# An edge network on one core: the first layer's products moved among those of the third, on alternating halves of TensorE

## The chip, the cores and the metric

One core of a Trainium2 chip runs the whole kernel. The metric is the device time of one execution in microseconds. Three runs of the kernel before are given, and one more execution was profiled.

## What is computed

One layer of a graph network: 12500 nodes and 400000 edges, 128 channels, the edges sorted by destination. Cut to what matters here:

```python
h = relu(layernorm(x))
msg_src = h @ w_src + b_src
msg_dst = h @ w_dst
message = msg_src[src] + msg_dst[dst]
rad = silu(silu(edge_attr_32 @ w1 + b1) @ w2 + b2) @ w3 + b3   # 32 -> 64 -> 64 -> 128
message = message * edge_weight * rad
message = message @ w_sep + b_sep        # split by head: alpha part, value part
score = einsum(smooth_leaky_relu(alpha), alpha_dot)            # 8 heads
att = softmax of score over the edges of one destination
x + segment_sum(value * att, dst) @ w_proj + b_proj
```

## The kernel before

**Stages.** The first 250 us or so make the rows of the nodes (msg_src, msg_dst) and, on DVE, POOL and SP, tables by *item*. An item is 256 edges (CE) with destinations in one block of 128 nodes. Among these tables are `ea_rows` (edge weights), `rel_rows` (destination within the block), and masks. SP stores them in `store_rows` (line 512), 13 times in all, between the stores of the nodes. Then comes the edge stage, which takes most of the time, and at the end a stage that divides by the sum, projects and adds x.

**The edge stage** works in *tiles* of two items: 512 edges, TE. There are 832 tiles, in groups of 16. The loops are written out: every engine has its own `step(g, j)` for tile t = 16 g + j, and `stream` (line 56) calls them one after the other. The engines meet by semaphores alone. So the order of the work on each engine is the order of the calls in its `step`.

PE's step (line 1302) has for tile t, in this order:

- four transposes of the gathered source rows `gath` into xT_ps (line 1308), on top of what dst_part has put there for the tile;
- `z1` of tile t+1 (line 1222): the first layer. `attr` holds the 32 attributes of 4 x 128 edges on its 128 partitions: two items, each with two rows of 128 edges. Two products of 128 columns, each with a [128, 128] weight that is zero but for two blocks, write z_ps;
- `aggregate` of tile t-28 (line 1259): four products with the one-hot matrix;
- every fourth tile `scores` (line 1272): four products with 32 output rows each, on four column groups of the array;
- steps of the softmax of the group before, spread over the tiles;
- a_ps = wa times msgT (line 1324); `z2` of t+1 (line 1230), the second layer; four products into v_ps (line 1329);
- `radial` of t+1 (line 1235): the third layer. The weights stand twice, on partitions 0 to 63 and 64 to 127, and each item's 256 edges are one product with 64 rows on its half of the array (`tile_position`), into its own bank of rad_ps;
- `dst_part` of t+1 (line 1246): four products that add the destination rows, by a one-hot `hotT`.

DVE's step (line 1133): msgT(t) = xT_ps * rads; `weigh` of t-27; `accumulate` of t-28; hotT of t+2; a softmax step; the second part of the smooth leaky relu (`sil`, line 1152); `scale_rad` of t+1 (line 1092), which makes rads = (rad_ps + b3) * ea_bc. ACT's step (line 1190): `first` of t+1 (h1 from z_ps), the copy of the values of t-1, silu of a_ps, `second` of t+1 (h2 from z_ps). POOL (line 1013) does nothing but four gathers of 128 rows each per tile; the gathers for tile t wait until the transposes of tile t-4 have freed their buffer. SP's step (line 983) issues the loads for tile t+3: attr after z1 of t-1, win (rows of two destination blocks) after dst_part of t-1, rel_bc, ea_bc, and the store of a finished tile.

**The order of the edges** of a tile is item-major everywhere: columns 256 i + 128 r + e, with item i, row r. So `ea_bc`, `rads`, `xT_ps`, `msgT` and the scores all have the two rows of item 0 first.

Names: s_z1, s_h2, s_rad, s_rads, s_xT, s_msg are the semaphores that count finished steps of these names.

## Time and profile before

| what | value |
| --- | --- |
| runs | 6434.4, 6415.81, 6412.7 us; median 6415.8 |
| the profiled execution | 6437.54 us, of which the span of the core is 6435.8 us |
| busy | PE 84%, PE's weight loads 64%, DVE 67%, ACT 33%, POOL 57% |
| mean granted clock of TensorE | 0.939 |
| matmul records | 33185; a float32 product makes two, one for each of its passes; a transpose and a product of dst_part make one |

"PE" is the matmul itself, "PEld" the load of its weights, "DVE" VectorE, "ACT" ScalarE, "POOL" GpSimd, "SPq" what SP's queue issues. In brackets behind a row of the timeline stands the idle time ahead of it and what ended it. "remote" means that the wait ended by a semaphore whose sender the profile did not find; "issue" that the engine waited for nothing that it shows. The start of a matmul is recorded, its end is modelled.

### The profile page before, as it was taken

The page shows a single profiled execution, that of the slowest core. Times are in us where ns is not written, and L with a number is a line of the kernel's source. Part 1 is how long each engine was busy: PE and PEld are TensorE (multiplying, and loading weights), DVE is VectorE, ACT ScalarE, POOL GpSimd, SP SyncE. Part 2 cuts the span into 40 slices and gives each one's busy share as a digit, 9 for nine tenths or more (in the row PEclk, how much of TensorE's full clock was granted, in tenths as well). Part 3 has the DMA queues.
Part 4 walks back from the last instruction along what each step waited for, and adds up shares of the span by engine and source line. Part 5 has one row for each costly group of instructions (what it writes and reads, how often), then busy time and mean ns, then how long its engine had stood idle before and what let it go on. Part 6 is the DMA issues. An engine that isn't in the chain of part 4 may idle for free. (4 is left out here: it accounts for less than half of the span.)

```text
span 6435.8 us, 116650 instructions
## 1 busy us (share of the span) xinstructions
PE 5384.9 (84%) x33185; PEld 4096.3 (64%) x33185; DVE 4284.9 (67%) x8642; ACT 2111.8 (33%) x4768; POOL 3690.3 (57%) x3491
## 2 busy tenths in 40 slices
PE   4578888888888888888888888888888888888885
PEld 3456666666666666666666666666666666666664
DVE  5446667666676666666666666676766666666677
ACT  2333333333333333333333333333333333333321
POOL 2355665665566565656655555666665656655524
PEclk8799999999999999999999999999999999999985
DMA  5555555565555655556555555565655555655544
GB/s 173 166 145 162 158 163 162 162 166 156 156 164 159 162 159 162 160 154 165 163 162 161 153 164 155 165 168 160 169 162 163 163 160 160 164 156 154 157 102 129
DMA packets 1076155, 1020.87 MB, mean 159 GB/s; under 512 B 188372, under 2 KB 911096, under 8 KB 1075199
## 3 DMA queue, kind: packets, MB, share of 16 engines
q1 hardware_dynamic: 945211, 774.42, 42.8%
q0 software_dynamic: 108784, 223.44, 13.7%
q10 hardware_dynamic: 21524, 15.49, 0.9%
q8 instruction: 281, 4.60, 0.3%
q14 instruction: 355, 2.91, 0.2%
HBM read 863.59 MB, written 152.34 MB: 158 GB/s over the span
## 5 line engine op out<-in xcount | busy, mean ns | idle before, releaser
L1022 POOL DMA_INDIRECT gath<-msg_src,idx x3328 | 3559.6, 1070 | 2410.8 <-issue 1036.3
L1169 ACT ACTIVATE h<-z_ps,b 128x256 f32<-128x256 f32 x832 | 394.6, 474 | 2623.7 <-PE z_ps L1227 1635.1
L1268 PE MATMUL rad_ps<-wval,hot 128*128 128x136 f32 x6656 | 1026.9, 301 | 181.9 <-DVE rads L1096 142.7
L1324 PE MATMUL a_ps<-msgT,wa 128*128 128x512 f32 x1664 | 930.1, 641 | 251.8 <-DVE msgT L1140 241.3
L1140 DVE TENSOR_TENSOR msgT<-xT_ps,rads 128x512 f32<-128x512 f32 x832 | 575.7, 692 | 779.4 <-remote 423.0
L1268 PEld LDWEIGHTS rad_ps<-wval,hot 128*128 128x128 f32 x6656 | 908.0, 205 | 246.7 <-DVE rads L1096 178.6
L1096 DVE SCALAR_TENSOR_TENSOR rads<-rad_ps,b,ea_bc 128x512 f32<-128x512 f32 x832 | 623.0, 749 | 599.8 <-PE rad_ps L1242 369.7
L1208 ACT ACTIVATE sil<-a_ps,ba 128x512 f32<-128x512 f32 x832 | 572.5, 688 | 1287.4 <-PE a_ps L1324 636.4
L1242 PE MATMUL rad_ps<-h,w 64*128 64x256 f32 x3328 | 609.1, 444 | 364.1 <-ACT h L1175 219.3
L1329 PEld LDWEIGHTS v_ps<-wv,msgT 128*128 128x128 f32 x6656 | 874.3, 193 | 56.5 <-issue 9.4
L1329 PE MATMUL v_ps<-wv,msgT 128*128 128x128 f32 x6656 | 888.6, 277 | 0.0
L1152 DVE SCALAR_TENSOR_TENSOR sil<-a_ps,sil 128x512 f32<-128x512 f32 x832 | 566.6, 681 | 226.3 <-ACT sil L1208 97.2
L1255 PEld LDWEIGHTS xT_ps<-hotT,win 128*128 128x128 f32 x3328 | 467.2, 197 | 291.2 <-issue 291.2
L1255 PE MATMUL xT_ps<-hotT,win 128*128 128x256 f32 x3328 | 644.9, 318 | 0.0
L1233 PEld LDWEIGHTS z_ps<-h,w 128*128 128x128 f32 x1664 | 312.5, 192 | 485.1 <-issue 477.4
L1324 PEld LDWEIGHTS a_ps<-msgT,wa 128*128 128x128 f32 x1664 | 257.7, 194 | 496.5 <-DVE msgT L1140 376.7
L1110 DVE TENSOR_TENSOR wval<-vals,wT 128x512 f32<-128x512 f32 x832 | 569.9, 685 | 0.0
L1104 DVE TENSOR_TENSOR hot<-iota_row,rel_tab 128x512 f32<-128x512 f32 x832 | 567.1, 682 | 0.0
L1242 PEld LDWEIGHTS rad_ps<-h,w 64*128 64x128 f32 x3328 | 259.5, 191 | 476.8 <-ACT h L1175 231.8
L1227 PE MATMUL z_ps<-attr,w 128*128 128x128 f32 x3328 | 541.4, 288 | 21.5 <-DMA attr<-in_edge_attr_t 21.5
L1233 PE MATMUL z_ps<-h,w 128*128 128x256 f32 x1664 | 508.4, 387 | 52.6 <-issue 47.9
L1308 PE MATMUL xT_ps<-ident,gath 128*128 128x128 f32 x3328 | 531.3, 285 | 0.0
(227 smaller groups left out, 5132.4 us busy)
## 6 DMA issues: line engine op xcount, KB each, us to landing
win<-msg_dst SPq DMA_DIRECT2D x1664, 128.0 KB
ea_bc<-ea_rows SPq DMA_DIRECT2D x832, 256.0 KB
sums<-run SPq DMA_DIRECT2D x832, 136.0 KB
rel_bc<-rel_rows SPq DMA_DIRECT2D x832, 128.0 KB
attr<-in_edge_attr_t SPq DMA_DIRECT2D x1664, 32.0 KB
gath<-msg_src,idx POOLq DMA_INDIRECT x3328
msg_dst<-dst_parts SPq DMA_DIRECT2D x98, 128.0 KB, 1.9
pen_g<-pen_rows SPq DMA_DIRECT2D x208, 32.1 KB
```

The lines of the kernel that those rows point to most:

```text
L1022: pool.indirect_dma_start(gath[:, u, s], None, msg_src, bass.IndirectOffsetOnAxis(ap=idx[:, j // 8, at:at + 1], axis=0)).then_inc(s_gath[u ...
L1096: dve.scalar_tensor_tensor(rads[:, j % 2].rearrange("p (i e) -> p i e", i=2), rad_ps[:, :, 0:CE], b3[:, :], ea_bc[:, j % U].rearrange("p ( ...
L1104: dve.tensor_tensor(hot[:, u], iota_row[:, :].unsqueeze(1).broadcast_to((P, SUB, P)), rel_tab[:, bass.ds(SUB * a, SUB)].unsqueeze(2).broad ...
L1110: dve.tensor_tensor(wval[:, u, :, :, 0:AH], vals[:, bass.ds(G * (g % 2) + j, 1)].rearrange("p o s (h k) -> p (o s) h k", h=H), wT[:, :, at ...
L1140: dve.tensor_tensor(msgT[:, q], xT_ps[:, :], rads[:, q], ALU.mult).then_inc(s_msg, 1)
L1208: act.activation(sil[:, j % 8], a_ps[:, :], ACT.Silu, bias=ba[:, :]).then_inc(s_sil, 1)
L1233: pe.matmul(z_ps[:, 0:CE], lhsT=w2[:, :], rhs=h1[:, j % 2], start=True, stop=True).then_inc(s_z2, 1)
L1242: last = pe.matmul(rad_ps[:, i, 0:CE], lhsT=w3[rows, :], rhs=h2[rows, j % 2], start=True, stop=True, tile_position=(FC * i, 0))
L1255: last = pe.matmul(xT_ps[:, cols], lhsT=win[:, j % U, i, n], rhs=hotT[:, j % 2, cols], start=(i == 0 and n == 0), stop=False, skip_group_c ...
L1268: last = pe.matmul(rad_ps[:, i, CE:CE + AW], lhsT=hot[:, j % 2, s], rhs=wval[:, j % 2, s].rearrange("p h k -> p (h k)"), start=(r == 0), s ...
L1324: pe.matmul(a_ps[:, :], lhsT=wa[:, :], rhs=msgT[:, q], start=True, stop=True).then_inc(s_a, 1)
L1329: last = pe.matmul(v_ps[:, s * P:(s + 1) * P], lhsT=msgT[:, q, s * P:(s + 1) * P], rhs=wv[:, :], start=True, stop=True)
```

## The change

Four things are changed together.

1. **z1.** w1 is [128, 128] now: for each item's 64 partitions two blocks, row r to output columns 64 r to 64 r + 63. z1 is two products with 64 rows, one per item, on one half of the array each, with 128 columns and all 128 outputs. h1 and h2 so have row r on the partitions of half r, and items side by side. z1 counts s_z1 twice per tile; its second product waits for the first.
2. **radial.** Four products of 128 columns in place of two of 256: for each item the row of half 1, then that of half 0, into the bank of the row. `radial` of tile t+1 begins with z1's first product of tile t+2 (half 0) and ends with its second (half 1). z1 is no longer called behind the transposes. The order of halves is 0, 1, 0, 1, 0, 1.
3. **Half-major edges.** xT_ps, ea_bc, rads and msgT have row 0 of both items first, then row 1 (columns 256 r + 128 i + e). dst_part writes two runs of 128 columns 256 apart; transposes and v use `half_major`; `ea_rows` is stored by two DMAs per chunk, and counts 96 for 80.
4. **Scores.** The softmax still wants item-major edges, so each group of scores is eight products of 256 columns, in place of four of 512: one item for all four tiles, then the other.

```diff
-        w1 = sb("w1", [P, 2, P])
+        w1 = sb("w1", [P, P])
...
-                        loads.append((w1[RAD * (2 * i + r):RAD * (2 * i + r + 1), r, cols], fc_w1))
+                        loads.append((w1[RAD * (2 * i + r):RAD * (2 * i + r + 1), FC * r:FC * (r + 1)], fc_w1))
...
+                ea_by_half = ea_rows.rearrange("(t i) e -> t (i e)", i=2).rearrange("t (r i e) -> t i r e", r=2, i=2)
...
-                    sp.dma_start(ea_rows[rows, :], ea_g[:, u]).then_inc(s_out[u], 16)
+                    for r in range(2):
+                        sp.dma_start(ea_by_half[P // 2 * k:P // 2 * (k + 1), :, r], ea_g[:, u, P * r:P * (r + 1)]).then_inc(s_out[u], 16)
...
+            def half_major(s):
+
+                at = P * (2 * (s % 2) + s // 2)
+                return slice(at, at + P)
+
+            def of_item(v, i):
+                return v.rearrange("p (r i e) -> p i r e", r=2, i=2)[:, i]
...
-                    need(sp, s_z1, t - U + 1)
+                    need(sp, s_z1, 2 * (t - U + 1))
...
-                    dve.scalar_tensor_tensor(rads[:, j % 2].rearrange("p (i e) -> p i e", i=2), rad_ps[:, :, 0:CE], b3[:, :],
-                                             ea_bc[:, j % U].rearrange("p (i e) -> p i e", i=2), ALU.add, ALU.mult).then_inc(s_rads, 1)
+                    dve.scalar_tensor_tensor(rads[:, j % 2].rearrange("p (r e) -> p r e", r=2), rad_ps[:, :, 0:CE], b3[:, :],
+                                             ea_bc[:, j % U].rearrange("p (r e) -> p r e", r=2), ALU.add, ALU.mult).then_inc(s_rads, 1)
...
-                    act.wait_ge(s_z1, t + 1)
+                    act.wait_ge(s_z1, 2 * t + 2)
...
-                def z1(g, j):
+                def z1(g, j, i):
                     t = G * g + j
-                    pe.wait_ge(s_attr[j % U], 32 * (4 * g + j // U) + 32)
-                    need(pe, s_h2, t)
-                    for r in range(2):
-                        last = pe.matmul(z_ps[:, r * P:(r + 1) * P], lhsT=w1[:, r], rhs=attr[:, j % U], start=True, stop=True)
-                    last.then_inc(s_z1, 1)
+                    rows = slice(FC * i, FC * (i + 1))
+                    if i == 0:
+                        pe.wait_ge(s_attr[j % U], 32 * (4 * g + j // U) + 32)
+                        need(pe, s_h2, t)
+                    else:
+                        pe.wait_ge(s_z1, 2 * t + 1)
+                    pe.matmul(z_ps[:, i * P:(i + 1) * P], lhsT=w1[rows, :], rhs=attr[rows, j % U], start=True, stop=True,
+                                     tile_position=(FC * i, 0)).then_inc(s_z1, 1)
...
                 def radial(g, j):
                     t = G * g + j
+                    ahead = there(t + 1)
                     pe.wait_ge(s_h2, t + 1)
+                    if ahead:
+                        z1(*later(g, j, 1), 0)
                     need(pe, s_rads, t)
                     need(pe, s_run, 2 * (t - LAG))
                     for i in range(2):
-                        rows = slice(FC * i, FC * (i + 1))
-                        last = pe.matmul(rad_ps[:, i, 0:CE], lhsT=w3[rows, :], rhs=h2[rows, j % 2], start=True, stop=True,
-                                         tile_position=(FC * i, 0))
+                        for r in (1, 0):
+                            rows = slice(FC * r, FC * (r + 1))
+                            last = pe.matmul(rad_ps[:, r, i * P:(i + 1) * P], lhsT=w3[rows, :], rhs=h2[rows, j % 2, i * P:(i + 1) * P],
+                                             start=True, stop=True, tile_position=(FC * r, 0))
                     last.then_inc(s_rad, 1)
+                    if ahead:
+                        z1(*later(g, j, 1), 1)
...
-                            last = pe.matmul(xT_ps[:, cols], lhsT=win[:, j % U, i, n], rhs=hotT[:, j % 2, cols],
+                            last = pe.matmul(of_item(xT_ps[:, :], i), lhsT=win[:, j % U, i, n], rhs=hotT[:, j % 2, cols].rearrange("p (r e) -> p r e", r=2),
                                              start=(i == 0 and n == 0), stop=False, skip_group_check=True)
...
-                    for a in range(4):
-                        last = pe.matmul(sc_ps[32 * a:32 * a + 32, :], lhsT=adot[:, w], rhs=sil[:, (4 * w + a) % 8], start=(w == 0), stop=(w == 3),
-                                         tile_position=(0, 32 * a), skip_group_check=True)
+                    for half in range(2):
+                        cols = slice(CE * half, CE * (half + 1))
+                        for a in range(4):
+                            last = pe.matmul(sc_ps[32 * a:32 * a + 32, cols].rearrange("p (r e) -> p r e", r=2), lhsT=adot[:, w], rhs=of_item(sil[:, (4 * w + a) % 8], half),
+                                             start=(w == 0 and half == 0), stop=(w == 3), tile_position=(0, 32 * a), skip_group_check=True)
...
-                            last = pe.matmul(xT_ps[:, s * P:(s + 1) * P], lhsT=gath[:, j % U, s], rhs=ident[:, :], is_transpose=True,
+                            last = pe.matmul(xT_ps[:, half_major(s)], lhsT=gath[:, j % U, s], rhs=ident[:, :], is_transpose=True,
                                              start=False, stop=True, skip_group_check=True)
                         last.then_inc(s_xT, 1)
-                        if there(t + 1):
-                            z1(*later(g, j, 1))
...
-                            last = pe.matmul(v_ps[:, s * P:(s + 1) * P], lhsT=msgT[:, q, s * P:(s + 1) * P], rhs=wv[:, :], start=True, stop=True)
+                            last = pe.matmul(v_ps[:, s * P:(s + 1) * P], lhsT=msgT[:, q, half_major(s)], rhs=wv[:, :], start=True, stop=True)
```

## Rows read from the trace of the kernel before

**Rows 1.** The page, section 1: busy us (share of the span) xinstructions.

```profile
PE 5384.9 (84%) x33185; PEld 4096.3 (64%) x33185; DVE 4284.9 (67%) x8642; ACT 2111.8 (33%) x4768; POOL 3690.3 (57%) x3491
```

**Rows 2.** Windows of the edge stage: length, busy (x) by engine, PEclk, DMA share, GB/s.

```profile
1000.00:2000.00 1000.00, 866.44 (x5423) 660.72 (x5422) 676.21 (x1310) 338.69 (x745) 600.61 (x559) 0.96 0.59 161
...
5000.00:6000.00 1000.00, 857.95 (x5351) 653.73 (x5350) 667.90 (x1289) 335.33 (x737) 590.94 (x553) 0.95 0.58 159
```

**Rows 3.** Waits from 1000 to 6000 us: us in total, times, longest.

```profile
ACT h L1169 <- PE z_ps L1227: 1360.7, 456, 4.0
...
POOL gath L1022 <- PE xT_ps L1308: 830.3, 356, 7.2
...
DVE msgT L1140 <- remote: 364.7, 182, 2.7
PEld a_ps L1324 <- DVE msgT L1140: 305.1, 306, 1.9
POOL gath L1022 <- remote: 301.7, 169, 2.6
DVE rads L1096 <- PE rad_ps L1242: 298.6, 329, 3.5
...
DVE msgT L1140 <- PE xT_ps L1308: 268.0, 298, 1.8
...
DVE rads L1096 <- remote: 154.8, 70, 4.9
```

**Rows 4.** Timeline of one tile: start us, us, engine, line, operation, idle before.

```profile
3029.72 1.36 POOL L1022 DMA_INDIRECT gath<-msg_src,idx  x1 [1.69 <-PE xT_ps L1308]
...
3030.68 0.59 PE L1233 MATMUL z_ps<-h,w 128*128 128x256 f32 x2
...
3031.11 1.05 PE L1329 MATMUL v_ps<-wv,msgT 128*128 128x128 f32 x8
...
3032.09 0.70 PE L1242 MATMUL rad_ps<-h,w 64*128 64x256 f32 x4
...
3032.72 0.74 PE L1255 MATMUL xT_ps<-hotT,win 128*128 128x256 f32 x4
3033.09 0.74 DVE L1096 SCALAR_TENSOR_TENSOR rads<-rad_ps,b,ea_bc 128x512 f32<-128x512 f32 x1
...
3033.30 0.60 PE L1308 MATMUL xT_ps<-ident,gath 128*128 128x128 f32 x4
...
3033.74 0.61 PE L1227 MATMUL z_ps<-attr,w 128*128 128x128 f32 x4
3033.89 0.95 POOL L1022 DMA_INDIRECT gath<-msg_src,idx  x1 [0.30 <-issue]
...
3034.18 1.09 PE L1268 MATMUL rad_ps<-wval,hot 128*128 128x136 f32 x8
...
3035.81 0.69 DVE L1140 TENSOR_TENSOR msgT<-xT_ps,rads 128x512 f32<-128x512 f32 x1 [1.98 <-remote]
...
3036.56 1.13 PE L1324 MATMUL a_ps<-msgT,wa 128*128 128x512 f32 x2 [1.28 <-DVE msgT L1140]
3036.56 1.36 POOL L1022 DMA_INDIRECT gath<-msg_src,idx  x1 [1.73 <-remote]
```

**Rows 5.** Line 1242 from 1000 to 6000 us: ns min/median/max, first and last start.

```profile
L1242 PE MATMUL rad_ps<-h,w x2800: 376/480/793, 1000.3 to 5997.0; 64*128 64x256 f32 x187
```

**Rows 6.** Timeline, PE's scores of four tiles and the product behind them.

```profile
3022.61 1.06 PE L1278 MATMUL sc_ps<-sil,adot 128*32 128x512 f32 x8
...
3023.60 1.12 PE L1324 MATMUL a_ps<-msgT,wa 128*128 128x512 f32 x2
```

**Rows 7.** Groups from 1000 to 6000 us: busy us, mean ns, idle before.

```profile
L1227 PE MATMUL z_ps<-attr,w 128*128 128x128 f32 x2800 | 454.1, 287 | 0.0
```

**Rows 8.** The store of `ea_rows`, then SP's longest wait from 50 to 260 us.

```profile
L516 SPq DMA_DIRECT2D ea_rows<-ea_g x13: 425/440/502, 103.2 to 234.8; - x13
...
SPq L508 <- DVE src_out L673: 45.0, 26, 24.0
```

More of the change, by code:

```diff
@@ L538, in _ @@
                 sp.wait_ge(s_line, 48)
-                sp.wait_ge(s_out[0], 80 * ((NK + 1) // 2) + 16)
-                sp.wait_ge(s_out[1], 80 * (NK // 2))
+                sp.wait_ge(s_out[0], 96 * ((NK + 1) // 2) + 16)
+                sp.wait_ge(s_out[1], 96 * (NK // 2))
                 for j in range(S):
@@ L555, in gather_rows @@
                     need(pool, s_row, RS * (k - 1))
-                    need(pool, s_out[u], 80 * (k // 2))
+                    need(pool, s_out[u], 96 * (k // 2))
                     pool.sem_inc(s_go, 1)
@@ L682, in item_steps @@
                     d = drow[:, u, 1:CE + 1]
-                    need(dve, s_out[u], 80 * (k // 2))
+                    need(dve, s_out[u], 96 * (k // 2))
                     need(dve, s_turn, k - 1)
@@ L711, in indices @@
                     dve.wait_ge(s_turn, k + 1)
-                    need(dve, s_out[u], 80 * (k // 2))
+                    need(dve, s_out[u], 96 * (k // 2))
                     dve.tensor_copy(idx_t[:, u].rearrange("p (i r) -> p i r", r=2),
@@ L1333, in step @@
                             dst_part(*later(g, j, 1))
-                z1(0, 0)
+                z1(0, 0, 0)
+                z1(0, 0, 1)
                 z2(0, 0)
```

## The prediction

> **What bounds the kernel now.** I read the page first. PE is busy for 84% of the span, more than any other engine [rows 1]. That looks like a kernel bound by TensorE. The five windows of 1000 us between 1000 and 6000 (the first and the last stand there) have a granted clock of 0.96 and 0.95, and 866 and 858 us of PE, and say that the edge stage is uniform, so one price per tile times 832 tiles will do [rows 2]. Then I read who waits for whom, in 5000 us that hold 700 tiles [rows 3]. a_ps waits for DVE's msgT in 306 of the 700 tiles, so in the other 394 (56%) PE itself is late. msgT waits for the transposes, and so does POOL with its next four gathers (356 + 169 = 525 times). So there is also a ring: transposes, POOL's four gathers, next transposes.
>
> The timeline of one tile shows the odd part of this ring [rows 4]. The transposes end at 3033.90 (3033.30 + 0.60), and rads ends at 3033.83. Yet msgT starts at 3035.81, and POOL's next gather at 3036.56 names the same late release. PE's own rows run on: the z1 products and the aggregation are issued meanwhile. What came late was the news of the transposes' end, 1.9 us late, and about 1.0 us after the fourth gather ended (3033.89 + 0.95 = 3034.84). I take this tile for the pattern: news of PE's results is late while POOL's fourth gather runs, and for about 1 us after. The waits that the profile puts down to nothing on the core ("remote") are the plain cases of it: msgT 182 times, 364.7 us, and rads, for radial's result, 70 times, 154.8 us, 2.2 us each [rows 3]. From one first gather to the next it is 6.84 us in this tile (3029.72 to 3036.56), of which gathers and their gaps take 5.12. So many tiles go by gathers plus late news, not by PE's sum of work.
>
> **The change, part by part.** I cost PE's stretch from radial to the destination products.
>
> Before: radial to dst_part is 0.63 us (3032.09 to 3032.72), transposes to z1 0.44, z1 to aggregation 0.44 (3033.74 to 3034.18), 1.07 for radial and z1 together [rows 4]. Inside radial the two halves already overlap: two passes of 256 columns take 0.21 us each when alone (z2 to v, 3030.68 to 3031.11, is 0.43 for two), so four in a row would be 0.86. A first pass is recorded with 480 ns and a second with 376 [rows 5], so 0.10 us is the cold weight load. 0.63 - 0.10 - 0.43 leaves 0.10 us behind it, which I read as the change back to the whole array.
>
> After: a pass of 128 columns is 0.11 (z1, four in 0.44). The first z1 product has its result when its two passes are out: 0.61 for four passes less two of 0.11 is 0.39, plus 0.10 cold, so 0.49 us after the start. The last product now waits for that result on PE's own queue. From msgT's end to a_ps is 0.06 (3036.50 to 3036.56) [rows 4], so it begins at 0.55, pays 0.10 cold and 0.22 for its passes, and 0.10 to leave the halves: 0.97. So dst_part and the transposes come 0.34 us later than before (0.97 for 0.63), radial's result 0.22 us later (0.10 + 6 x 0.11 + 0.16 = 0.92 for 0.70), but the aggregation 0.10 us sooner (0.97 for 1.07).
>
> The Trainium skill, TensorEngine Tiling (Array Packing), Key Properties, has tiles work independently, and its Gotcha 1 bars two row tiles from one PSUM bank at a time. Both z1 products write z_ps, so the wait between them is what that gotcha asks for. By the independence alone, with no wait, the stretch would be 0.10 + 6 x 0.11 + 0.10 = 0.86; the rows of before show the overlap in radial, but no wait within it.
>
> **Term 1, later transposes.** Where the news is held until the gathers are over, 0.34 us more disappears: the tile above has 1.9 us of room. Where msgT waits for PE's work alone it counts in full. 298 waits on the transposes average 0.9 us [rows 3], and I cannot split them by cause; bounds are none and all 298 of 700. I take a quarter of the tiles, 208 x 0.34 = +71 us (bounds 0 and 354 x 0.34 = 120).
>
> **Term 2, PE waits for its own news.** Before, no PE instruction waits for a PE result in this stage, so late news of PE never stopped PE. Now everything behind the last product (dst_part, transposes, aggregation, scores, a_ps) stands behind it. rads <- remote shows how often radial's news, due 0.2 us after the new one, is plainly held: 70 of 700 tiles, 83 of 832. Before, msgT came 0.75 (rads) after the release; now 0.06 + 0.32 + 0.10 + 0.58 (dst_part, 3032.72 to 3033.30) + 0.60 (transposes) = 1.66. That is 0.9 us more, 83 x 0.9 = +75 us. Bounds: 0, if the news is always in time; and 399 of 700 tiles (all in which rads waits for radial at all [rows 3]), 474 x 0.9 = +427. I take the low count because most of the 329 short waits may be radial's plain length.
>
> **Term 3, PE's sum.** 0.10 us sooner for aggregation and a_ps, worth it where PE is late for a_ps: 56% of 832 is 466, -47 us. Bounds: 0, and -83 for all tiles.
>
> **Term 4, scores.** Eight records in 0.99 us (3022.61 to a_ps at 3023.60), two rounds of four overlapping products [rows 6]. Now four rounds of half the length: the same columns, 0.86, with two more starts. No row shows such short ones. Bounds -0.05 and +0.15 us per group of four tiles; I take +0.05, 208 x 0.05 = +10.
>
> **Term 5, what costs nothing.** z1 for the tile after next needs its attributes about 1.1 us sooner; z1 has no idle time ahead of it in 2800 records [rows 7], and its transfer was issued three tiles ahead, about 20 us. If that cover went, PE would stand at the first product. h1 starts sooner, and ACT waits 1360.7 us there anyway [rows 3]. Strided operands of transposes, dst_part and v keep their counts and columns; the nearest rows show no price for a stride, so 0 to 0.05 us a tile, taken as 0. The 13 more stores of the ahead-of-time rows are 13 x 0.44 = 5.7 us on SP's queue, which waits 45.0 us for rows of nodes there [rows 8]: +1 (bounds 0 and 12, for the smaller packets). SP's other waits only change their counts.
>
> Sum: 71 + 75 - 47 + 10 + 1 = +110 us on the profiled run of 6437.5, so 6548. The median of the runs shown is 6415.8, 22 lower; from it the forecast is **6526 us**.
>
> **The rivals.** *Faster:* PE's work is the bound after all, and the wait is always met. Then radial and z1 take 0.86 for 1.07, 0.21 us a tile: 466 x 0.21 = 98, so 6318; over all tiles 175, so 6241. For: 84% busy and 394 tiles with a late PE. Against: transposes come later in every reading, and they feed both msgT and POOL. Decided by whether the wait on the first product is met within 0.5 us. 0.27.
>
> *No change:* gathers and held news set the pace (6.84 us in the tile shown), and 0.34 us more ahead of the transposes vanishes in 1.9. 6416. For: 525 waits of POOL. Against: this pace times 832 is 5691 us, and the stage takes longer, so other tiles carry time. 0.17.
>
> *Much slower:* the first product's news is late in most tiles in which radial's is waited for. 427 in place of 75: 6415.8 + 71 + 427 - 47 + 11 = 6878. It decides if PE's idle time ahead of the last product is over 0.9 us in half of the tiles. 0.11.
>
> *It doesn't do what it says:* the short products don't overlap, since each has weights of its own to load. 12 passes x 0.11 + 0.20 = 1.52 for 1.07: +0.45 in 466 tiles, 210, and 0.89 for dst_part in 208, 185: 6811. The overlap in [rows 5] speaks against it. 0.05.
>
> *The forecast,* moderately slower by the sum: 0.40.
>
> **How the numbers follow.** This measurement can tell about 0.3%, 19 us. Faster by more: 0.28 (the first rival and a trace of the forecast's low side). Within: 0.17. Slower: 0.55. The likeliest case alone spans 6440 (term 2 at nothing) to 6650 (terms 1 and 4 at their ends, and twice term 2). The range, with both signs in it, is 6310 to 6700: it takes in the first rival's price for 56% of the tiles, and leaves out its all-tiles form and the two dear cases.
>
> **What the profile will show.** Right: radial and z1 as one group, dst_part some 0.97 us behind its start; a new wait "PE z_ps <- PE z_ps" or "remote", in about a tenth of the tiles longer than 1 us; transposes ending later against the release; POOL waiting longer for xT_ps. Wrong: dst_part at 0.86 or less in nearly all tiles and no idle ahead of the last product (the first rival); a gap between first gathers unchanged at 6.8 with the later transposes (no change); idle ahead of the last product in half of the tiles (much slower). The forecast falls if news of PE's results in the changed kernel is in time in the middle of POOL's gathers.

## The result: 4% slower, and the profile after

The changed kernel takes 6685.3 us (median of 9 runs, 6671.9 to 6709.2), the kernel before 6428.2 us (10 runs): a ratio of 1.040, 95% interval 1.038 to 1.043. That is 257 us more, where the prediction had 110. The profiled execution took 6684.14 us, its span 6682.4.

The page, section 1, of the changed kernel:

```profile
PE 5439.9 (81%) x38177; PEld 4291.3 (64%) x38177; DVE 4279.6 (64%) x8642; ACT 2115.5 (32%) x4768; POOL 3698.2 (55%) x3491
```

PE works 55 us more than in [rows 1], and stands still for the rest, 192 us, of the 247 us by which the span grew. So the question is above all what PE waits for. Two windows of the edge stage, to be read beside [rows 2]:

```profile
1000.00:2000.00 1000.00, 838.41 (x6047) 659.86 (x6045) 655.03 (x1272) 325.45 (x718) 581.35 (x540) 0.96 0.57 156
...
5000.00:6000.00 1000.00, 843.24 (x6079) 663.25 (x6077) 653.31 (x1268) 330.11 (x725) 583.96 (x543) 0.96 0.57 156
```

The granted clock is nearly what it was: a mean of 0.96 from 1000 to 6000 us in both, and 0.933 for 0.939 over the whole. The groups of PE's instructions from 1000 to 6000 us show what it waits for: busy us and mean ns of one, and behind the second bar the idle time ahead and what ended it. First the kernel before:

```profile
L1268 PE MATMUL rad_ps<-wval,hot 128*128 128x136 f32 x5596 | 844.7, 297 | 137.5 <-DVE rads L1096 123.9 <-issue 8.7
L1324 PE MATMUL a_ps<-msgT,wa 128*128 128x512 f32 x1398 | 778.9, 639 | 196.3 <-DVE msgT L1140 194.0 <-issue 1.3
...
L1242 PE MATMUL rad_ps<-h,w 64*128 64x256 f32 x2800 | 511.3, 443 | 307.5 <-ACT h L1175 182.2 <-issue 112.7 <-DVE run L1130 12.5
...
L1233 PE MATMUL z_ps<-h,w 128*128 128x256 f32 x1398 | 424.4, 385 | 32.2 <-issue 28.1 <-ACT h L1169 1.9
```

and the changed one (line 1288 is the aggregation, 1344 a_ps, 1241 the first layer, 1260 radial):

```profile
L1288 PE MATMUL rad_ps<-wval,hot 128*128 128x136 f32 x5377 | 843.1, 303 | 544.6 <-DVE rads L1107 452.6 <-issue 89.7
L1344 PE MATMUL a_ps<-msgT,wa 128*128 128x512 f32 x1344 | 777.9, 662 | 67.6 <-DVE msgT L1151 61.8 <-issue 4.9
L1241 PE MATMUL z_ps<-attr,w 64*128 64x128 f32 x2692 | 620.8, 311 | 197.6 <-remote 66.1 <-ACT h L1186 60.5 <-issue 36.5
L1260 PE MATMUL rad_ps<-h,w 64*128 64x128 f32 x5384 | 562.3, 284 | 0.0
...
L1247 PE MATMUL z_ps<-h,w 128*128 128x256 f32 x1344 | 414.0, 391 | 0.0
```

The 5000 us hold 700 tiles before and 673 after (2800 and 2692 records, four a tile): 7.14 and 7.43 us a tile. Divided by the tiles, idle time of PE goes

| ahead of | before, us a tile | after |
| --- | --- | --- |
| the aggregation | 0.20 | 0.81 |
| a_ps | 0.28 | 0.10 |
| radial (after: the first layer, ahead of it and between its products) | 0.44 | 0.29 |
| the second layer | 0.05 | 0 |
| all | 0.96 | 1.20 |

So 0.24 us a tile are new idle time, and 0.05 a longer sum of work (4190.3 for 4326.5 us busy in all). Over 832 tiles that is 0.29 x 832 = 241 us, nearly all of the 257. One wait has grown beyond the rest: the aggregation's for rads. It was not a term of the prediction. But others have shrunk, and experiment 10 will show that most of this growth comes with a part of the change that costs nothing. The waits of the same stretch:

```profile
ACT h L1180 <- remote: 991.2, 326, 4.3
POOL gath L1033 <- PE xT_ps L1330: 932.8, 387, 7.1
DVE rads L1107 <- remote: 603.3, 241, 4.1
...
DVE rads L1107 <- PE rad_ps L1260: 475.7, 373, 2.9
...
DVE msgT L1151 <- remote: 166.6, 160, 3.2
...
PE z_ps L1241 <- remote: 66.1, 27, 3.2
...
PE z_ps L1241 <- PE z_ps L1241: 32.7, 72, 1.1
```

Beside [rows 3]: radial's news, plainly late for rads in 70 tiles before, is so in 241. The news of the transposes, late for msgT 182 times, still is 160 times, but costs 166.6 us for 364.7. Set beside POOL's gathers, these late starts show one pattern. Of the 241 of rads, 228 come when a row of gathers has ended, with a median of 1.0 us after its end. Before it is 64 of 70, with a median of 1.1 us, and for msgT all 182, with 1.0 us. The timeline shows a tile whose first product's news is held, and one where it is in time:

```profile
3005.68 0.37 PE L1241 MATMUL z_ps<-attr,w 64*128 64x128 f32 x1
...
3005.97 0.64 PE L1260 MATMUL rad_ps<-h,w 64*128 64x128 f32 x7
3006.68 0.95 POOL L1033 DMA_INDIRECT gath<-msg_src,idx  x1 [0.30 <-issue]
...
3008.76 0.79 PE L1241 MATMUL z_ps<-attr,w 64*128 64x128 f32 x2 [2.14 <-remote]
3008.83 0.75 DVE L1107 SCALAR_TENSOR_TENSOR rads<-rad_ps,b,ea_bc 128x512 f32<-128x512 f32 x1 [2.68 <-remote]
...
3009.48 1.22 PE L1275 MATMUL xT_ps<-hotT,win 128*128 128x256 f32 x4
...
3023.09 0.37 PE L1241 MATMUL z_ps<-attr,w 64*128 64x128 f32 x1
...
3023.75 0.27 PE L1260 MATMUL rad_ps<-h,w 64*128 64x128 f32 x1
...
3024.05 0.74 PE L1275 MATMUL xT_ps<-hotT,win 128*128 128x256 f32 x4
...
3024.62 0.60 PE L1330 MATMUL xT_ps<-ident,gath 128*128 128x128 f32 x4
...
3025.20 0.75 DVE L1107 SCALAR_TENSOR_TENSOR rads<-rad_ps,b,ea_bc 128x512 f32<-128x512 f32 x1 [1.02 <-PE rad_ps L1260]
3026.00 1.19 PE L1288 MATMUL rad_ps<-wval,hot 128*128 128x136 f32 x8 [0.78 <-issue]
```

In the first, the product of 3005.68 is over within half a microsecond, but the one that waits for it, and rads, which waits for radial, both start at 3008.8, 1.1 to 1.2 us after the last gather ended (3007.63). In the second, dst_part follows 0.96 us after the first product (forecast 0.97). Radial's last pass ends at about 3024.02 (3023.75 + 0.27). Rads starts 1.2 us later, and the aggregation, right behind the transposes on PE, waits for rads (3025.95). Before, the first layer's 0.44 us stood between the two.

### The profile page after: what moved, and what is told of

It is laid out like the page before. It is cut to its first block and busy times, and to the rows that moved or that the text cites. A ratio compares the mean times of both kernels' runs of the same rounds, so it can differ in the third digit from the quotient of the medians.

```text
span 6682.4 us, 126619 instructions
## 1 busy us (share of the span) xinstructions
PE 5439.9 (81%) x38177; PEld 4291.3 (64%) x38177; DVE 4279.6 (64%) x8642; ACT 2115.5 (32%) x4768; POOL 3698.2 (55%) x3491
## 5 line engine op out<-in xcount | busy, mean ns | idle before, releaser
L1288 PE MATMUL rad_ps<-wval,hot 128*128 128x136 f32 x6656 | 1067.4, 308 | 661.2 <-DVE rads L1107 526.9
L1344 PE MATMUL a_ps<-msgT,wa 128*128 128x512 f32 x1664 | 972.7, 668 | 129.2 <-DVE msgT L1151 122.4
L1241 PE MATMUL z_ps<-attr,w 64*128 64x128 f32 x3328 | 772.3, 313 | 268.9 <-remote 97.5
L1349 PEld LDWEIGHTS v_ps<-wv,msgT 128*128 128x128 f32 x6656 | 903.2, 197 | 49.3 <-issue 0.5
L1241 PEld LDWEIGHTS z_ps<-attr,w 64*128 64x128 f32 x3328 | 503.4, 189 | 404.0 <-remote 104.9
L1260 PE MATMUL rad_ps<-h,w 64*128 64x128 f32 x6656 | 699.8, 285 | 0.0
L1247 PEld LDWEIGHTS z_ps<-h,w 128*128 128x128 f32 x1664 | 334.0, 201 | 435.1 <-issue 433.5
L1260 PEld LDWEIGHTS rad_ps<-h,w 64*128 64x128 f32 x6656 | 561.0, 190 | 0.1
```

Source lines behind the costliest of these rows:

```text
L1241: pe.matmul(z_ps[:, i * P:(i + 1) * P], lhsT=w1[rows, :], rhs=attr[rows, j % U], start=True, stop=True, tile_position=(FC * i, 0)).then_in ...
L1247: pe.matmul(z_ps[:, 0:CE], lhsT=w2[:, :], rhs=h1[:, j % 2], start=True, stop=True).then_inc(s_z2, 1)
L1260: last = pe.matmul(rad_ps[:, r, i * P:(i + 1) * P], lhsT=w3[rows, :], rhs=h2[rows, j % 2, i * P:(i + 1) * P], start=True, stop=True, tile_ ...
L1288: last = pe.matmul(rad_ps[:, i, CE:CE + AW], lhsT=hot[:, j % 2, s], rhs=wval[:, j % 2, s].rearrange("p h k -> p (h k)"), start=(r == 0), s ...
L1344: pe.matmul(a_ps[:, :], lhsT=wa[:, :], rhs=msgT[:, q], start=True, stop=True).then_inc(s_a, 1)
L1349: last = pe.matmul(v_ps[:, s * P:(s + 1) * P], lhsT=msgT[:, q, half_major(s)], rhs=wv[:, :], start=True, stop=True)
```

## The experiments

The kernel before was timed beside each group of experiments, on the same chip: 6422.5 us for experiments 1 to 4, 6315.0 for 5 to 8, 6438.3 for 9 to 12, 6446.6 for 13 to 16 and 6436.9 for 17 and 18. Ratios are to that one, with their 95% intervals, and across groups only ratios are compared. The medians divided by each other differ from these ratios by up to 0.3%.

### Where the loss sits: the parts of the change

**1. The first layer on the full array, ahead of radial, with no wait of its own** (all else as changed).

```diff
+ w1 zero-padded per item, [P, 2, P]
+ def z1(g, j): for i in range(2): pe.matmul(z_ps[:, i * P:(i + 1) * P], lhsT=w1[:, i], rhs=attr[:, j % U], ...)
+ radial: z1 of t + 2, both products; then the four short products
```

> The changed kernel, but z1's two products use the whole array again (weights padded with zeros), both stand ahead of radial's four short products, and PE does not wait for its own result. The destination products stay late: about 0.1 cold + 0.44 for z1 + 0.63 for radial, some 1.07 us after the start, later than the 0.97 of the changed kernel. Theory A (PE's wait for its own late news makes the loss): 6430 to 6510 us, and radial's products run straight into dst_part in nearly all tiles. Theory B (the order makes it: radial's result and the transposes come later, and the aggregation then waits for rads): no gain against the changed kernel, 6650 to 6750 us, with the aggregation waiting for rads for some 450 us in 5000.

6695.7 us, 1.043 (1.037 to 1.048): as slow as the change, as theory B had it. Of PE's idle time:

```profile
L1283 PE MATMUL rad_ps<-wval,hot 128*128 128x136 f32 x5368 | 826.9, 300 | 539.8 <-DVE rads L1107 519.9 <-issue 18.4
```

The aggregation waits as long for rads, 0.80 us a tile (672 tiles) for 0.81. But this isn't a clean test of PE's wait for its own result. With that wait gone, PE's idle time did fall, from 1.20 to 1.06 us a tile, and the two products on the full array put as much back: PE is busy for 6.38 us a tile in place of 6.23. So the run shows that the loss stays without that wait, and not that the wait had no price.

**2. The first layer back in its old place** (full array; half-major edges, short radial products and halved scores stay).

```diff
- radial: z1 of t + 2 among the products
+ step: z1 of t + 1 behind the transposes, as before
```

> The changed kernel, but z1 on the whole array and back behind the transposes, with no wait of PE for itself. Radial keeps its four short products, the edges stay half-major, scores stay in halves. Both theories A and B: as the kernel before, 6410 to 6450 us. If it is 6480 us or more, a part of the loss lies in the half-major layout, the short products or the scores, and in neither theory.

6500.4 us, 1.012 (1.008 to 1.015). Both theories gave 6410 to 6450, so a part of the loss is in neither: it lies in the edge order, the short radial products or the halved scores.

**3. The kernel before with an own wait alone:**

```diff
  def dst_part(g, j):
+     pe.wait_ge(s_rad, t + 1)
```

> The kernel before with one thing added: dst_part waits for radial's result (PE's own news) of the same tile. Were news always in time, dst_part would start at about 0.70 + 0.06 in place of 0.63 us after radial, which is 0.13 us in each tile. Theory A: late news stops PE, as in the changed kernel; 6550 to 6800 us, stretches from radial to dst_part of over 1.5 us in more than a tenth of the tiles. Theory B: only the 0.13 us, 6430 to 6530 us.

6568.5 us, 1.020 (1.015 to 1.026), in the range for late news that stops PE. Idle ahead of dst_part was 0.0; now

```profile
L1256 PE MATMUL xT_ps<-hotT,win 128*128 128x256 f32 x2728 | 538.1, 322 | 268.6 <-PE rad_ps L1242 124.8 <-remote 113.3
```

and the aggregation's 137.5 is 0.0. A wait of PE for its own result does cost in the kernel before, some 130 us by the ratio; part of it takes the place of the aggregation's.

**4. The kernel before with scores in halves:**

```diff
- for a in range(4): pe.matmul(sc_ps[32 * a:32 * a + 32, :], ..., rhs=sil[:, (4 * w + a) % 8])
+ for half in range(2):
+     for a in range(4): pe.matmul(sc_ps[32 * a:32 * a + 32, cols], ..., rhs=sil[:, (4 * w + a) % 8, cols])
```

> The kernel before, with the scores as eight products of 256 columns in place of four of 512 (edges stay item-major). Both theories: within 10 us of the kernel before, 6410 to 6440 us. A third one, that the sixteen short records cost PE what they cost in starts (up to 0.2 us per group of four tiles on the way to a_ps), gives 6450 to 6480 us.

6580.4 us, 1.024 (1.020 to 1.028), above all that was expected: the surprise of the study, for a part that I had priced at 10 us.

**9. The changed kernel with whole scores, and 10. the same with the first layer in its old place** (full array).

```diff
- for half in range(2): for a in range(4): 256 columns each
+ for a in range(4): 512 columns, out and rhs with axes i, r exchanged
```

> The changed kernel with the scores as four products of 512 columns again (read in item order from the half-major tile by the access pattern). If the loss of split scores adds to the rest (2.4% alone in the kernel before): 1.5 to 2% above the kernel before. If the order of z1 and radial makes the whole loss under late news: 3.5 to 4.3% above it, as the changed kernel.

> Half-major edges and four short radial products, z1 on the whole array in its old place, scores whole: what is left of the change without the move and without the split. If the split is what cost 1.2% with z1 in its old place: from 1% below to 0.3% above the kernel before, like the kernel before with short products (0.5% below). If the half-major layout costs: 1% above.

Experiment 9: 6605.7 us, 1.023 (1.018 to 1.029), between the two ranges expected and nearer to the first. Experiment 10: 6399.7 us, 0.994 (0.991 to 0.997), faster than both kernels. With experiment 2 these give a table:

| | first layer in its old place | moved, as two short products |
| --- | --- | --- |
| scores whole | 0.994 | 1.023 |
| scores halved | 1.012 | 1.040 |

Half-major edges and short radial products gain 0.6%. Halving the scores costs 1.7 to 1.8 points in either column, moving the first layer 2.9 in either row; they add up.

What the move does is read from experiments 10 and 9, which differ by it alone. The aggregation in the one and in the other, and late news of radial in experiment 10:

```profile
L1280 PE MATMUL rad_ps<-wval,hot 128*128 128x136 f32 x5632 | 856.2, 296 | 467.7 <-DVE rads L1107 434.9 <-issue 29.6
```

```profile
L1288 PE MATMUL rad_ps<-wval,hot 128*128 128x136 f32 x5424 | 854.8, 304 | 557.9 <-DVE rads L1107 464.2 <-issue 90.9
```

```profile
DVE rads L1107 <- remote: 592.4, 246, 4.0
```

Experiment 10 is faster than the kernel before, and yet its aggregation waits 0.66 us a tile for rads (before: 0.20), and radial's news is late 246 times (before: 70, changed: 241). So most of what the changed kernel shows beyond the kernel before, late news of radial and the wait for rads, comes with the short radial products and the edge order, and there it is paid back: idle time ahead of radial is 0.14 us a tile for 0.44, and ahead of a_ps 0.14 for 0.28. The move itself, from experiment 10 (704 tiles) to 9 (678):

| us a tile | 10 | 9 |
| --- | --- | --- |
| idle ahead of the aggregation | 0.66 | 0.82 |
| idle ahead of a_ps | 0.14 | 0.08 |
| idle ahead of radial (9: the first layer, ahead of it and between its products) | 0.14 | 0.22 |
| idle ahead of the second layer | 0.01 | 0 |
| PE busy | 6.15 | 6.25 |

Of the 0.22, 0.15 (99.5 us) is PE's wait for its own result, in 106 tiles. That PE is busy longer isn't the first layer's doing: in the list of groups the products that both kernels share (all but the first and third layer's) add up to 5.79 us a tile in experiment 9 and 5.66 in 10, and the granted clock of the stretch is 0.96 and 0.98.

**8. Short radial products in the kernel before:**

```diff
+ for r in range(2):
+     for i in range(2): pe.matmul(rad_ps[:, i, r * P:(r + 1) * P], lhsT=w3[rows, :], rhs=h2[rows, j % 2, r * P:(r + 1) * P], ...)
```

> The kernel before with radial as four products of 128 columns alternating on the halves, z1 and all else as they were. Theories A and B: no difference, 6400 to 6440 us. Theory C (radial's news is later with more and shorter products): 6470 to 6520 us, most of what the changed kernel with z1 in its old place lost, with rads starting over 1.6 us after radial in place of 1.3.

6286.5 us, 0.995 (0.992 to 0.999), a little better than both theories' "no difference". Late news of radial and the wait for it are here too (rads waits for "remote" 169 times, 408.4 us), but not the loss: other waits of PE fall.

```profile
L1269 PE MATMUL rad_ps<-wval,hot 128*128 128x136 f32 x5720 | 863.3, 295 | 340.8 <-DVE rads L1096 305.8 <-issue 29.5
...
L1243 PE MATMUL rad_ps<-h,w 64*128 64x128 f32 x5720 | 517.1, 300 | 87.9 <-issue 44.2 <-ACT h L1175 42.0 <-DVE run L1130 1.5
```

**What halved scores do.** Not what their name says. The scores of one group in the changed kernel, beside [rows 6]:

```profile
3041.00 1.07 PE L1300 MATMUL sc_ps<-sil,adot 128*32 128x256 f32 x16
3042.00 1.13 PE L1344 MATMUL a_ps<-msgT,wa 128*128 128x512 f32 x2
```

1.00 us for 0.99: the products cost nothing more. The loss is in waits elsewhere on PE. Of experiment 4 (to be read beside 182.2 us, 52 times, in the kernel before):

```profile
PE rad_ps L1242 <- ACT h L1175: 313.8, 89, 6.1
```

of experiment 10, and of experiment 2, which differs from it by halved scores alone:

```profile
PE rad_ps L1254 <- ACT h L1186: 34.5, 10, 6.2
```

```profile
PE rad_ps L1254 <- ACT h L1186: 126.4, 38, 6.0
```

With the first layer moved it is the same: idle time that ended by this wait is 15.5 us, 4 times, in experiment 9, and 60.5 us, 21 times, in the changed kernel. What such a wait is, the timeline of experiment 4 shows:

```profile
3029.60 0.59 PE L1233 MATMUL z_ps<-h,w 128*128 128x256 f32 x2
...
3030.03 1.05 PE L1331 MATMUL v_ps<-wv,msgT 128*128 128x128 f32 x8
...
3032.07 1.19 POOL L1022 DMA_INDIRECT gath<-msg_src,idx  x1 [0.30 <-issue]
3034.33 0.69 ACT L1208 ACTIVATE sil<-a_ps,ba 128x512 f32<-128x512 f32 x1 [5.42 <-remote]
3034.92 0.47 ACT L1175 ACTIVATE h<-z_ps,b 128x256 f32<-128x256 f32 x1
...
3035.44 0.70 PE L1242 MATMUL rad_ps<-h,w 64*128 64x256 f32 x4 [4.35 <-ACT h L1175]
```

a_ps and z2 were out by 3030.2. ACT hears of them at 3034.33, 1.07 us after the last gather of the row ended (3033.26), and PE, through h2, with it. It is the same held news as in [rows 4], only longer and on a result for which PE has nothing else to do. Here the row of four gathers began at 3027.91, ahead of a_ps and the second layer, and so took in the news of both. Halving the scores makes this meeting more frequent; why it does so, by which shift in the order of the two engines, I could not show.

### Where the loss comes from: the gathers

**5. and 6. Before and after without the gathers** (all of gath holds one constant). **7. Before with the same bytes by one plain transfer a tile on SP's queue. 11. and 12. Before and after with two of the four gathers.**

```diff
- for s in range(SUB): pool.indirect_dma_start(gath[:, u, s], None, msg_src, idx...).then_inc(s_gath[u], 16)
+ pool.sem_inc(s_gath[u], 64)                                          # 5, 6
+ sp.dma_start(gath[:, u], msg_src[first:first + TE, :]...)            # 7
+ for s in range(2): ...                                               # 11, 12
```

Experiments 5, 6, 7, 11 and 12 leave out the gathering of all or half of the rows, so their output is another one; they measure time only.

> The kernel before without its gathers in the edge stage: gath is filled once with a constant and POOL only counts; every other instruction stays. Theory A (news of PE's results is late because of the gathers): news in time in nearly all tiles, no 'remote' waits for PE's results, and PE's own sum is the pace: about 0.97 + 0.43 + 0.98 + 0.63 + 0.58 + 0.44 + 0.44 + 0.92 + 0.25 = 5.6 to 5.9 us a tile, 5150 to 5400 us in all. Rival (the other loads, or PE itself, make news late): late news stays, 5800 us or more.

> The changed kernel without its gathers, in the same way. Theory A: with news in time the change is what its sum says for PE, 0.10 us a tile less: 40 to 120 us below the kernel before without gathers. Theory B (the order costs, whatever the news): 100 to 250 us above it.

> The kernel before with the same bytes loaded for gath by one plain transfer per tile from SP's queue (rows in order, so other values), and no gather on POOL. If it is the traffic into SBUF that delays news of PE's results: 6200 to 6450 us and late news as before. If it is POOL's gathers (its descriptors): news in time, 5200 to 5600 us.

> The kernel before with two of its four gathers per tile (the other half of gath is a constant). POOL's round takes about 2.6 in place of 5.1 us. Theory A: late news only around the two gathers, 5240 to 5600 us, with about half of radial's and the transposes' news late or less.

> The changed kernel with two of its four gathers per tile. Theory A, in which the loss comes with late news alone: between the 9 us of no gathers and the 257 us of four, 20 to 130 us above the kernel before with two gathers. Theory B: 150 us or more above it.

| gathers a tile | before | after | the change |
| --- | --- | --- | --- |
| four | 6428.2, ratio 1 | 6685.3, 1.040 | +257 |
| two | 5251.0, 0.814 (0.811 to 0.817) | 5295.1, 0.821 (0.818 to 0.824) | +44 |
| none | 5240.5, 0.829 (0.823 to 0.834) | 5249.6, 0.830 (0.825 to 0.836) | +9 |
| plain transfers | 5445.6, 0.862 (0.856 to 0.868) | | |

A window of experiment 5, and the whole of what its counterpart, experiment 6, shows of PE's waits (1000 to 5000 us):

```profile
1000.00:2000.00 1000.00, 1000.00 (x6761) 779.67 (x6760) 841.56 (x1635) 419.20 (x927) 0.00 (x0) 1.00 0.56 154
```

```profile
PE rad_ps L1288 <- DVE rads L1107: 7.5, 42, 0.2
```

Without gathers PE hardly ever stands, its granted clock is 1.00, and no news of it is late. Two gathers a tile leave 5251.0 us, also without one "remote" wait. So the 17 to 19% that four cost are not in proportion to their number. Whether the row of four does it, or four a tile however they are spaced, these runs don't tell apart. Nor is it the bytes: plain transfers keep the clock at 0.99 to 1.00 and cost 205 us, without one "remote" wait. And the change costs 0.2% without gathers, 0.8% with two a tile and 4.0% with four. The 9 us of experiment 6 lie outside both ranges that I had given, 40 to 120 us below the kernel before or 100 to 250 above: with news in time the 0.10 us a tile that PE's sum promised isn't seen either.

**13 to 18. All gathers in place, but POOL waits ahead of each until the one two (or three) back has landed.**

```diff
+ if n >= K: pool.wait_ge(s_gath[n % K], 16 * (n // K))     # n: number of the gather, K = 2 or 3
  pool.indirect_dma_start(...).then_inc(s_gath[n % K], 16)
```

> The kernel before, where POOL waits ahead of each gather until the gather before the last has landed, so that at most two are under way. My theory (news of PE's results is held while a third and fourth gather are queued behind others): with at most two under way the news is in time, rads <- remote falls from 154.8 us to under 20, and the transfers of gathers are not shorter in sum. The time depends on how long a gather takes to land: under 3 us each, four take under 6 us and it is faster than before, down to 5700; at 4 us each it is 8 us a tile and about 6700. Rival (POOL's issuing itself, whatever is under way, holds the news): the news stays late and the time is 6450 to 6700.

> The same with at most three gathers under way. Theory: a third is enough to hold the news for a part of the tiles, so rads <- remote lies between 20 and 155 us and the time between 6000 and 6450. Rival (only the length of the row of issues counts): as before, within 1%.

> The changed kernel with at most two gathers under way. Theory: with the news in time the change costs little, so it is within 1% of the kernel before with the same pacing (9 us without gathers, 44 us with two a tile), and rads <- remote falls from 603.3 us to under 50. Rival (the wait of PE on its own result is dear in itself): 2 to 4% above the kernel before with the same pacing.

> Half-major edges, four short radial products, the first layer in its old place and whole scores (6399.74 us, 0.6% faster than before), with at most two gathers under way. Theory: the same as the kernel before with this pacing or up to 1% faster. Rival: if its gain came from hiding late news it is gone here, and the two are equal within 0.3%.

> Half-major edges, short radial products, the first layer in its old place and whole scores, with at most three gathers under way. Each alone gave 0.994 and 0.986 of the kernel before. If what pacing gives back is time in which PE waits for h2 with its news held (182.2 us in the kernel before, 34.5 us in the version with short products, in 5000 us), the two take away the same waits and don't add: 0.983 to 0.990. If they are independent: 0.98 (6320). Rival: with radial's news late in most tiles, pacing moves it under the gathers as with two under way, and it is slower than before.

> The changed kernel with at most three gathers under way. Theory: news is still held with three under way (rads <- remote was 341.1 us in the kernel before with this pacing), so the change's loss stays: 3 to 5% above the kernel before with the same pacing, 6540 to 6670. Rival (pacing by three already takes away what the change loses by): within 1.5% of it.

| under way | before | first layer old, scores whole | after |
| --- | --- | --- | --- |
| no limit | 1 | 0.994 | 1.040 |
| three | 0.986 (0.981 to 0.990) | 0.993 (0.990 to 0.995) | 1.032 (1.027 to 1.036) |
| two | 1.053 (1.048 to 1.058) | 1.059 (1.054 to 1.063) | 1.059 (1.055 to 1.064) |

With two, the change costs 0.5%, within the 1% expected, and late news is rarer: rads waits for "remote" 11 times, 34.1 us, in experiment 13 (expected: under 20) and 35 times, 104.5 us, in experiment 15 (under 50). But another thing rules there, so this isn't the clean test it was meant to be; the 6786.7 us of experiment 13 are above the 6700 expected at most, and experiment 16 is 0.5% slower than 13, where it was to be as fast or faster:

```profile
POOL gath L1027 <- DMA gath<-msg_src,idx: 1881.9, 1560, 3.8
ACT h L1174 <- PE z_ps L1232: 1110.5, 306, 8.2
...
PE xT_ps L1314 <- DMA gath<-msg_src,idx: 645.6, 397, 5.3
...
ACT h L1174 <- remote: 392.7, 75, 7.9
```

PE waits 645.6 us for gathers that it had never waited for, all three versions end within 0.6% of each other, and ACT still has news late 75 times. Two under way are too few, and don't rule late news out. With three, PE doesn't wait for a gather, but news is as late as ever:

```profile
DVE rads L1103 <- remote: 341.1, 125, 5.6
```

That is more than the 20 to 155 us expected. All the same the kernel before gains 1.4% (6348.5 us), the best ratio found: PE's idle time ahead of radial is 241.3 us for 307.5, ahead of a_ps 105.3 for 196.3. The change keeps its loss (1.032 / 0.986 = 1.047, as expected), and experiment 17 falls outside what I expected (0.980 to 0.990): the gains of the short products and of three under way don't add. The two together are slower than three under way alone.

## Why the prediction was partly right

The sign and the range held, and so did the condition on which the forecast stood: news of PE's results is held until a row of gathers is over, and without that the change costs 0.2%. The size was wrong by more than a factor of two, and the path by which the loss reaches PE was in the main another one. The steps that failed are term 4, term 1 and term 3 with what it left out.

- **The stretch.** dst_part 0.97 us behind the first product: 0.96 measured, in the changed kernel and without gathers. Six products one after the other would have taken 1.52; "it doesn't do what it says" is out.
- **Term 4, scores (+10 us).** The step "the same columns, with two more starts" was right for the products (1.00 us for 0.99) and wrong as the price: 1.7 to 2.4%, 110 to 155 us. I costed the instructions and not what they move. Bounds worked out from a stretch of PE don't bound the cost where PE stands in a ring with another engine. This is the largest error of size.
- **Terms 1 to 3 (+99 us together)** stand for moving the first layer, which cost 2.9 points, some 190 us. Term 1's step (+71), that msgT would come later by the transposes and a_ps with it, failed: idle time ahead of a_ps fell, by 0.06 us a tile from experiment 10 to 9. Term 3's step (-47), 0.10 us less of PE's work and the aggregation that much sooner, failed too: PE is busy 0.11 us a tile longer (unrounded), 90 us over 832 tiles, at a lower granted clock, and the aggregation took rads to be there. I had worked out radial's result as 0.22 us later, and priced nothing for it, although the aggregation's wait for rads was in the profile (123.9 us). By the move alone that wait grew by 0.16 us a tile, 132 us. In the changed kernel it is 0.61 above the kernel before, but the rest comes with the short radial products, which as a whole lose nothing.
- **Term 2, PE waits for its own news (+75).** Waits ahead of the last product, "remote" and by z_ps, are 98.8 us in 673 tiles, 122 over all, in 99 tiles; of these, 27 wait 2.4 us on average (forecast: a tenth of the tiles, over 1 us each). The size is near. What would be gained without this wait alone isn't shown, since experiment 1 also lengthened the products. The Trainium skill, TensorEngine Tiling (Array Packing), Gotcha 1, asks for that wait, since both products write one PSUM bank. No run here left it out with both on halves, so what the bank would do isn't shown.
- **Term 5 (+1).** Nothing speaks against it: strides, stores and half-major edges are part of what gains 0.6% in experiment 10, and no run has them by themselves.
- **"Radial's news is plainly held in 83 of 832 tiles."** The count was read from the kernel before and taken over; it is 241 of 673. The move isn't what raised it: with the first layer in its old place it is 246 of 704 (experiment 10), and 169 of 715 with nothing changed but radial's shape (experiment 8). Why short products make it so isn't shown.
- **The rivals.** "No change" falls by 4.0%. "Faster" holds for one part of the change, the short radial products, alone. "Much slower" wanted long waits ahead of the last product in half of the tiles, and 27 of 673 have one.
- **A slip in a sum.** The ends given for the likeliest case, 6440 and 6650, come out at 6451 and 6671 from the terms. The range doesn't hang on it.

## What to carry to other kernels

Where one engine's results are heard late for a reason outside it, price an edit by what each result meets at its new time and by what work is left to cover the wait, not by the engine's sum. A count of late events in the old profile doesn't carry over once the events move, and a higher count isn't a loss by itself: experiment 10 has as many late results as the changed kernel and is 4.4% faster. An edit that "costs nothing" deserves a run of its own: the halved scores cost nothing where they stand and 2% elsewhere. And test the parts in a table of two by two: the wait that grows most between before and after need not be the one that costs.

## What the runs showed of the hardware

News of TensorE's results reaches ACT, DVE and TensorE itself up to several microseconds late while POOL issues four indirect gathers in a row: 4.1 us in experiment 4's timeline, and in the tiles shown until 1.0 to 1.2 us after the last one ended. With two gathers a tile, with none, and with the same bytes by plain transfers from SP, no wait from 1000 to 5000 us shows it. Those kernels are 14 to 19% faster than the kernel before. The Trainium skill, TensorE: Matmul & The Clock Gate, The cost: per-tile semaphore tail, has increments of a semaphore by TensorE one after the other, and a tail of 509 ns measured for sixteen of them; the 4.1 us here are eight times that, and no gather stands in that model. What on the chip holds the news is open.

A stall is paid twice. Behind the 2.14 us idle at 3008.76 the changed kernel's dst_part takes 1.22 us for 0.74. The granted clock, 1.00 from 3003 to 3006 us, is 0.50 from 3008.76 to 3012, the lower of the two levels (1.2 and 2.4 GHz), and 1.00 again from 3018 to 3021. Its mean is 1.00 without gathers and 0.96 with them. Experiment 10 has a mean granted clock of 0.952 over the whole and experiment 9 of 0.936; of the 206 us between them about 90 us are longer busy time of PE (4327.6 us in 704 tiles, 4240.6 in 678), and the rest is idle.
